# Sixteen-head attention with experts: zeros on TensorE ahead of the first transposes, a reordered head, and the output bias in 32 pieces

**Profile.** One profiled execution on the slowest core, in us unless ns is written; L12 is line 12 of the kernel. 1 busy time (PEld: TensorE's weight loads), 2 busy tenths in 40 slices (PEclk: granted clock), 3 DMA queues, 4 the chain that ended last, 5 costly groups with the idle time before them and its releaser, 6 DMA issues.

```text
span 1768.4 us, 45997 instructions
## 1 busy us (share of the span) xinstructions
PE 1491.2 (84%) x20128; PEld 950.7 (54%) x20128; DVE 1558.5 (88%) x2447; ACT 1711.1 (97%) x520; POOL 173.3 (10%) x185
## 2 busy tenths in 40 slices
PE   5887888887788899999999987887788787788788
PEld 3454554554555566666666655554455555455555
DVE  4569889998888999999999998899988988988797
ACT  4898999999999999999999999999999999999996
POOL 4406000111110000000000000132220000000000
PEclk8999999999999999999999999999999999999999
DMA  3200000110001110011110000000000000000000
GB/s 121 94 21 15 15 2 33 52 51 26 20 14 36 36 44 28 30 31 43 44 43 23 15 10 15 25 24 26 26 9 15 15 15 15 15 7 11 2 28 26
DMA packets 45822, 49.63 MB, mean 28 GB/s; under 512 B 7564, under 2 KB 38324, under 8 KB 45620
## 3 DMA queue, kind: packets, MB, share of 16 engines
q1 hardware_dynamic: 42176, 42.11, 7.4%
q0 software_dynamic: 2048, 4.20, 0.8%
q10 hardware_dynamic: 1396, 0.33, 0.1%
HBM read 30.50 MB, written 15.73 MB: 26 GB/s over the span
## 4 chain that ended last, share of the span: by engine, by line
ACT 77%; PE 17%; issue 3%; DVE 1%; DMA 1%; SPq 0%; POOL 0%; DVEq 0%
ACT Pr L1323 77%; PE bank L1186 10%; PE bank L960 2%; PE bank_b L1282 1%; PE bank L1255 1%; PE bank L1117 0%; DMA base<-in_L_attn_x_dram 0%; PE bank L604 0%; PE bank L1101 0%; PE bank L548 0%; PE bank L574 0%; PE bank L499 0%; PE bank L489 0%; PE bank L953 0%; PE bank L1468 0%
## 5 line engine op out<-in xcount | busy, mean ns | idle before, releaser
L1323 ACT ACTIVATE Pr<-T 128x4096 f32<-128x4096 f32 x477 | 1676.2, 3603 | 15.1 <-PE bank L1186 12.4
L1186 PE MATMUL bank<-Pr,Vst 128*32 128x256 f32 x15360 | 931.3, 382 | 240.8 <-ACT Pr L1323 129.2
L1186 PEld LDWEIGHTS bank<-Pr,Vst 128*32 128x32 f32 x15360 | 515.7, 109 | 538.0 <-issue 333.8
L1123 DVE COPY T<-bank 128x512 f32<-128x512 f32 x248 | 169.2, 685 | 47.7 <-PE bank L1117 46.4
L1107 DVE TENSOR_REDUCE negmax<-bank 128x2 f32<-128x512 f32 x248 | 158.8, 681 | 16.9 <-PE bank L1101 16.8
L1238 DVE SCALAR_TENSOR_TENSOR shared<-d_mantissa,shared 128x1024 f32<-128x1024 f32 x119 | 150.0, 1261 | 2.8
L1235 DVE SCALAR_TENSOR_TENSOR shared<-shared,d_scaled 128x1024 f32<-128x1024 f32 x119 | 145.1, 1219 | 0.1
L1232 DVE SCALAR_TENSOR_TENSOR d_mantissa<-d_mantissa 128x1024 f32<-128x1024 f32 x119 | 144.8, 1217 | 0.0
L1230 DVE SCALAR_TENSOR_TENSOR shared<-d_mantissa 128x1024 f32<-128x1024 f32 x119 | 144.7, 1216 | 0.1
L1282 PE MATMUL bank_b<-terms,ident 128*128 128x128 f32 x992 | 143.7, 277 | 0.3 <-DVE terms L1267 0.3
L1248 DVE TENSOR_SCALAR pv_s<-bank,row_scale 128x512 f32<-128x512 f32 x192 | 142.2, 740 | 0.9 <-PE bank L1186 0.8
(11 more groups left out here) (230 smaller groups left out, 935.4 us busy)
## 6 DMA issues: line engine op xcount, KB each, us to landing
Ks<-qk_parts SPq DMA_DIRECT2D x30, 288.0 KB
Qs<-qk_parts SPq DMA_DIRECT2D x90, 96.0 KB
qk_parts<-work SPq DMA_DIRECT2D x12, 384.0 KB, 3.4
work<-in_L_ffn_w_dram SPq DMA_DIRECT2D x16, 256.0 KB, 3.6
dispatched<-d_scaled SPq DMA_DIRECT2D x5, 512.0 KB, 6.0
region<-dispatched SPq DMA_DIRECT2D x8, 320.0 KB, 3.6
expert_out<-work SPq DMA_DIRECT2D x8, 320.0 KB, 2.8
out_dram<-base SPq DMA_DIRECT2D x8, 256.0 KB, 2.6
```

Source lines behind the costliest of these rows:

```text
L1123: nc.vector.tensor_copy(T[par][:, ds(p * BANK, BANK)], sc_bank[rr][:, :]).then_inc(sc_read, 1)
L1186: ins = nc.tensor.matmul(bank[VC * j:VC * (j + 1), half * SEQ:(half + 1) * SEQ], Vst[par][:, at:at + VC], moving, start=opens and half == ...
L1323: nc.scalar.activation(Pr[n % RING][:, :], T[par][:, :], ACT.Exp, scale=scales[u % 2][w]).then_inc(exp_done, 1)
```

**Timings so far.**

- median of three runs: 1771.12 us
- the profiled execution, its span: 1770.11 us, 1768.4 us
- ScalarE (ACT) busy: 1711.1 us, 97%
- VectorE (DVE) busy: 1558.5 us, 88%
- TensorE (PE) busy: 1491.2 us, 84%
- GpSimd (POOL) busy: 173.3 us, 10%
- first matmul: starts at 15.43 us
- exponentials of the first half, of the second half: start at 40.91 us and 49.20 us
- first attention product: starts at 51.37 us
- granted TensorE clock, 30 to 45 us: 0.50

**Reference program.**

```python
xn  = layernorm(x)                       # x: 16 x 256 x 128, f32
# attention: 16 heads of 8, 16 "wavelengths"
Q, K, V = xn @ Wq + bq, xn @ Wk + bk, xn @ Wv + bv
for wl in range(16):
    m = cos(phase[wl])                   # one factor per head
    s = (Q * m) @ (K * m).T / sqrt(8)
    s = s * cos(2.7e-12 * s * s)
    acc += weights[wl] * (softmax(s) @ V)
att = (acc / 16) @ Wo + bo
# experts: 8 of them, each token to its best one, capacity 640
ffn = combine(relu(dispatch(xn) @ w1 + b1) @ w2 + b2)
out = x + att + ffn
```

**Change tried.** TensorE gets 19 matmuls of the identity with a tile of zeros: six as soon as the constants are there, eight after the first quarter of x has landed, five of 256 columns after the variances are ready. They write to a bank that nobody reads then. In the head, the second half's scores follow directly on the first half's, and all four V blocks come after them. ScalarE and VectorE each copy two of the first half's four score banks; VectorE also copies the second half's row maxima, and takes V after the second half's scores. ScalarE loads the first unit's scales ahead of the head's copies instead of behind them. GpSimd adds the output bias in 32 operations of one 128x128 tile instead of four of eight tiles.

```diff
+            def keep_clock(n, cols):
+                for _ in range(n):
+                    nc.tensor.matmul(banks[0][:, 0:cols], ident[:, :], zeros[:, 0:cols].bitcast(f32), start=True, stop=True)
+
             pe.wait_ge(const_ready, 3)
+            keep_clock(6, BANK)
+            pe.wait_ge(x_in[0], 16)
+            keep_clock(8, BANK)
+            pe.wait_ge(var_ready, 1)
+            keep_clock(5, SEQ)
             turn_x(0)
             turn_x(1)
...
             spread_max(0)
             first_transposed(0)
-            pe.wait_ge(wv_in, 32)
-            pe_v(pe, 0)
             spread_max(1)
             first_transposed(1)
-            for n in range(1, NQ_SIDE):
+            pe.wait_ge(wv_in, 32)
+            for n in range(NQ_SIDE):
                 pe_v(pe, n)
...
-        def head_scalar(act):
-            for half in range(2):
-                act.wait_ge(nm_made, half + 1)
-                nc.scalar.activation(nm_wide[:, half * SEQ:(half + 1) * SEQ], (banks[5], banks[2])[half][:, 0:SEQ], ACT.Copy).then_inc(nm_spread, 1)
-                if half == 0:
-                    for b in range(HALF_B):
-                        act.wait_ge(t0_made, b + 1)
-                        nc.scalar.activation(T[0][:, b * BANK:(b + 1) * BANK], T0_LOW[b][:, :], ACT.Copy).then_inc(t0_low, 1)
+        def head_scalar(act, load=None):
+            if load:
+                load(act)
+            act.wait_ge(nm_made, 1)
+            nc.scalar.activation(nm_wide[:, 0:SEQ], banks[5][:, 0:SEQ], ACT.Copy).then_inc(nm_spread, 1)
+            for b in (0, 2):
+                act.wait_ge(t0_made, b + 1)
+                nc.scalar.activation(T[0][:, b * BANK:(b + 1) * BANK], T0_LOW[b][:, :], ACT.Copy).then_inc(t0_low, 1)
 
         def head_vector(dve):
+            for b in (1, 3):
+                dve.wait_ge(t0_made, b + 1)
+                nc.vector.tensor_copy(T[0][:, b * BANK:(b + 1) * BANK], T0_LOW[b][:, :]).then_inc(t0_low_v, 1)
+            dve.wait_ge(nm_made, 2)
+            nc.vector.tensor_copy(nm_wide[:, SEQ:2 * SEQ], banks[2][:, 0:SEQ]).then_inc(nm_spread, 1)
+            for b in range(HALF_B):
+                dve.wait_ge(t0_made, HALF_B + b + 1)
+                nc.vector.tensor_copy(T[0][:, (HALF_B + b) * BANK:(HALF_B + b + 1) * BANK], T0_HIGH[b][:, :]).then_inc(t0_high, 1)
             dve.wait_ge(wv_in, 32)
             dve_v(dve, 0)
             dve_v(dve, 1)
-            for b in range(HALF_B):
-                dve.wait_ge(t0_made, HALF_B + b + 1)
-                nc.vector.tensor_copy(T[0][:, (HALF_B + b) * BANK:(HALF_B + b + 1) * BANK], T0_HIGH[b][:, :]).then_inc(t0_high, 1)
             dve_v(dve, 2)
             dve_v(dve, 3)
...
             def pool_output_bias(pool):
 
                 pool.wait_ge(xn1_ready, SIDE_TILES)
-                for c in range(CHUNKS):
-                    b = base[:, c * CH:(c + 1) * CH, :]
-                    nc.gpsimd.tensor_tensor(b, b, bo_s[:, :].unsqueeze(1).to_broadcast([P, CH, D]), ALU.add).then_inc(biased, 1)
+                for t in range(TILES):
+                    nc.gpsimd.tensor_tensor(base[:, t, :], base[:, t, :], bo_s[:, :], ALU.add).then_inc(biased, 1)
```

More of the change, by code:

```diff
@@ L245, in attention_and_experts @@
         qk_made, q_copied, k_copied = sem("qk_made"), sem("q_copied"), sem("k_copied")
-        first_made, first_read, nm_made, nm_spread, t0_made, t0_low, t0_high = (sem(n) for n in (
-            "first_made", "first_read", "nm_made", "nm_spread", "t0_made", "t0_low", "t0_high"))
+        first_made, first_read, nm_made, nm_spread, t0_made, t0_low, t0_low_v, t0_high = (sem(n) for n in (
+            "first_made", "first_read", "nm_made", "nm_spread", "t0_made", "t0_low", "t0_low_v", "t0_high"))
         part_out = [sem(f"part_out{i}") for i in range(4)]
@@ L568, in pe_v @@
             if n < 2:
-                pe.wait_ge(t0_low, n + 1)
+                pe.wait_ge((t0_low, t0_low_v)[n], 1)
             else:
@@ L997, in pool_combine @@
                 s = slice(c * CH, (c + 1) * CH)
-                pool.wait_ge(biased, CHUNKS)
+                pool.wait_ge(biased, TILES)
                 pool.wait_ge(gathered[c], 16 * CH)
@@ L1323, in act_step, with load_first, act_first_halves @@
                 nc.scalar.activation(Pr[n % RING][:, :], T[par][:, :], ACT.Exp, scale=scales[u % 2][w]).then_inc(exp_done, 1)
-            def act_first_halves(act):
+            def load_first(act):
                 act.wait_ge(scales_ready, 1)
                 load_scales(act, 0)
+            def act_first_halves(act):
                 to = (Pr[0], Pr[1], third)
                 for half in range(2):
-                    act.wait_ge((t0_low, t0_high)[half], HALF_B)
+                    if half:
+                        act.wait_ge(t0_high, HALF_B)
+                    else:
+                        act.wait_ge(t0_low, HALF_B // 2)
+                        act.wait_ge(t0_low_v, HALF_B // 2)
                     s = slice(half * COLS // 2, (half + 1) * COLS // 2)
@@ L1400, in plain_tensor @@
                 pe.sem_inc(nm_turned, 2)
-                pe.wait_ge(t0_low, HALF_B)
+                pe.wait_ge(t0_low, HALF_B // 2)
+                pe.wait_ge(t0_low_v, HALF_B // 2)
                 pe.wait_ge(t0_high, HALF_B)
@@ L1539, in plain_scalar @@
             def plain_scalar(act):
+                head_scalar(act, load_first)
                 act_first_halves(act)
@@ L1930, in _ @@
                     pre_scalar(act)
-                    plain_or_general(act, then(head_scalar, plain_scalar), all_general_scalar)
+                    plain_or_general(act, plain_scalar, all_general_scalar)
                 @block.vector
```

**Outcome.** New time over old: 0.996, so close to no change.

The changed kernel takes 1763.76 us (median of six runs, 1761.86 to 1765.26); beside it the kernel before took 1771.36 us (1767.68 to 1772.53). The ratio is 0.996, 95% interval 0.9947 to 0.9972: 7.1 us less, between 5.0 and 9.4. (The medians alone differ by 7.6 us.)

The account below looks back on a forecast made before the run. The prediction took the head's serial chain and the bias stretch near 168 us to matter, with ScalarE's exponentials setting the pace between and after; head -0.6 and bias -5.8 sum to -6.4 us, so 1764.7 us, range 1758.5 to 1769.5.

Parts of the forecast that it names:

- The bias: Near 168 us: 32 short pieces shrink three waits to about 0.5 us each, 5.3 us, plus perhaps 0.5 us of the product.
- The zeros' length: Start of the kernel: zeros issued from 3.0 us end near 19.8 us, 4.4 us after the old start of real work.
- The head's first part: Head, after the zeros: 2.4 us later, as warm transposes and projections win back about 2 us of the delay.
- The head's second part: Head up to first product: second half's exponentials 4.9 us earlier, but V limits the gain to 2 us, plus 1 us clock.
- the 1 us for the clock: First attention product: 1 us saved of the 3.23 us it took at the lower clock.
- The head together: Start up to the first attention product: both parts net about -0.6 us.
- the sum: Whole kernel: head -0.6 and bias -5.8 give -6.4 us, so 1764.7 us.
- The slower side, 1780 us: Head: zeros stay at half speed, end near 31 us, head loses 14 us against 5.3 gained; chance of slower 0.06.

**Why the prediction was right, and how far its terms are shown.**

**The main cause.** The change is 7.1 us faster (1763.76 against 1771.36 us, ratio 0.996, 0.9947 to 0.9972), mostly because GpSimd adds the output bias in 32 short operations. With that edit alone the kernel took 1765.98 us, 5.5 us less (3.5 to 7.3). With the head's new order alone it took 1767.59 us, 3.2 us less (1.6 to 5.0), and with the zeros alone 1771.44 us, no difference (1.6 us less to 2.1 more). Added up that is 8.3 us, within the interval of the 7.1 measured (5.0 to 9.4).

**The bias, forecast at 5.8 us: right.** The forecast was that VectorE's tiny operations last 2.28 us because GpSimd's four long bias operations run beside them, that TensorE's stand of 5.98 us hangs on that chain, and that short pieces end it. In the changed kernel the same VectorE operations take 0.38 us and TensorE stands 0.47 us. The mechanism was tested by its size: with eight pieces the operations took 1.20 us. What the forecast left out: the bias lasts longer on GpSimd (16.66 us instead of 9.31), and VectorE's larger operations behind it are stretched, one from 1.21 to 1.52 us. With eight pieces the two operations behind the chain took 1.82 and 1.64 us instead of 0.82 and 0.69, and the time fell by only 1.9 us (0.4 to 3.7).

That VectorE's operations end with a GpSimd operation and not at their own pace agrees with what the Trainium skill says in "SBUF — State Buffer", section "Who interferes with whom": the two engines share a pair of SBUF ports. A VectorE operation with two inputs in SBUF contends for it with a GpSimd operation that reads SBUF, and so does one in a mode that uses both of VectorE's ports, which a cast can enter; whoever comes first keeps the pair for the whole instruction, and the other fully blocks. The trace agrees: 2.28 us for an operation with two inputs and 2.27 us for a cast of 16 columns, where each takes 0.17 us when GpSimd is still. The same section says that a reduction on this chip never contends; two reductions from PSUM took 1.29 us beside the long bias operations and 1.28 us away from them.

**The zeros' length: right.** They were forecast to end near 19.8 us, 4.4 us after the moment real work could start; they ended at 19.56 us, and at 20.43 us in the kernel with the zeros alone.

**The head's first part, forecast 2.4 us later: borne out.** Read from the chain of work that ended last in each profile, the first scores started at 23.82 us in the changed kernel and at 24.69 us with the zeros alone; in the five kernels without zeros they started between 21.02 and 22.21 us. That is 2.5 us later on average, and 2.2 us at the transposed scores (33.21 and 33.52 us against 30.14 to 32.33). Against the kernel before alone the delay shrinks from 1.8 us to 1.1 us between these two places, but in that one profile the clock fell early, at 28.0 us; it fell at 30.7 us in the kernel with only the bias in 32 pieces, which has the same head.

**The head's second part, forecast 3 us earlier: borne out in size.** The forecast had the second half's exponentials 4.9 us earlier but the first product only 2 us, held by V, plus 1 us because that product would no longer take 3.23 us. The new order alone brought 3.2 us (1.6 to 5.0). In the changed kernel the exponentials came 4.1 us earlier, with the zeros' delay in it, and the first product 0.9 us. V did hold the first product: in all four traces with the new order it waited for V's staging on GpSimd. It took 1.93 us in all four; in the old order it took 3.23, 3.58 and 3.17 us in three traces, but 1.94 us in the fourth, so the 1 us for the clock is not a gain of the order in every execution.

**The head together, forecast 0.6 us earlier: its size stays open.** By the two ratios the head of the changed kernel brought 1.6 us (7.1 less 5.5), and each ratio is uncertain by about 2 us, so 0.6 us is not refuted. The traces cannot decide it. The long stretch of exponentials began at 108.28 us in the changed kernel and at 110.32 us in the kernel before, 2.0 us earlier; but with the same old head it began at 106.35 us in the kernel with the bias in 32 pieces and at 107.81 us in the one with eight. That the sum came within 1 us of the measured 7.1 is therefore in part luck.

**The zeros as a part of the change: not worth their place.** The prediction let the warm clock win back about 2 of their 4.4 us and so had them cost 2.4. Alone, in the old order, they cost 0.4 us (1.6 less to 2.1 more), less than that; why, the runs do not show. Without them the changed kernel took 1760.61 us, and with fewer, so that they end before x is ready, 1760.02 us: by the ratios 10.1 and 11.7 us less than the kernel before, with intervals that overlap the change's. No run shows a gain from them, and no trace shows them raising the clock in the stretch where it was low: it stood at 0.50 from 33 us at the latest to 44 us at the earliest, with them and without.

**The slower side, 1780 us, did not come.** It needed the zeros to stay at half speed. In the changed kernel the weight loads between them came 0.86 us apart until 6.6 us and 0.43 us apart from 7.4 us on: the step from the lower to the full level, while the zeros ran without a gap. With the zeros alone that step came between 8.3 and 9.1 us.

**What to carry to other kernels.**

When an operation of a few columns lasts microseconds, look at what the engine that shares its path is doing at that moment, and cut that engine's work into pieces shorter than the chain can bear; but cut it finely, for pieces of middling length catch the next operations too. Work that only keeps an engine warm should end before the real work arrives: here 4 us of it too many earned nothing in the old order (1771.44 against 1771.59 us) and probably cost some 3 us in the new one (1763.76 against 1760.61 us). And a copy that comes earlier is worth only what the last thing the next stage waits for allows, here V.

**What the runs showed of the hardware.**

One profile of the head is worth no more than about 2 us either way. The kernel before and the one with only the bias cut have the same head, but TensorE's granted clock fell from 1.00 to 0.50 (2.4 to 1.2 GHz) at 28.0 us in one and at 30.7 us in the other, after the same work on the engine. Windows of the kernel before: length, busy time (and instructions) of PE, PEld, DVE, ACT and POOL, granted clock, DMA share and GB/s:

```profile
28.00:29.00 1.00, 0.46 (x2) 0.49 (x4) 0.97 (x2) 0.87 (x2) 1.00 (x1) 0.50 0.86 258
30.00:31.00 1.00, 1.00 (x16) 0.43 (x16) 0.39 (x1) 0.00 (x0) 0.00 (x0) 0.50 0.00 0
```

And with the bias cut alone:

```profile
28.00:29.00 1.00, 0.85 (x8) 0.76 (x8) 0.97 (x3) 0.47 (x2) 1.00 (x1) 1.00 0.63 187
30.00:31.00 1.00, 0.56 (x8) 0.51 (x12) 0.57 (x1) 0.38 (x1) 0.00 (x0) 0.84 0.00 0
```

The first attention product of the second kernel, and that of the kernel with the bias in eight pieces, again with the same head, against 51.37 us and 3.23 us before:

```profile
49.47 1.94 PE L1185 MATMUL bank<-Pr,Vst 128*32 128x256 f32 x32 [1.90 <-ACT Pr L1333]
49.37 3.58 PE L1186 MATMUL bank<-Pr,Vst 128*32 128x256 f32 x32 [2.57 <-ACT Pr L1334]
```

The long stretch of exponentials began at 110.32, 106.35 and 107.81 us in the three, up to 4 us apart with equal instructions up to there. The profiled execution of the kernel with 32 pieces was also the fastest of its eight runs (1762.46 us against a median of 1765.98). So the traces serve here to show the mechanism, and the repeated times to size it.

In the first microseconds the granted clock stands at 1.00 while the durations are those of the lower level: a projection of 512 columns took 2.05 us at 17.30 us and 1.02 us at 23.50 us. There the durations have to be read, not the column.
